# First 1024 rows of an adjacency pass in four sets of 256, one bank of sums each

### What is the reference?

```python
x = layernorm(x + (x + adj @ x))                # layer 0; x is 4096 x 128 f32, adj 4096 x 4096 int32
def layer(h, w_self, w_neigh):
    return relu(h @ w_self.T + (adj @ h) @ w_neigh.T)
h = layer(x, w_self_0, w_neigh_0)
h = layer(h, w_self_1, w_neigh_1)
out = layernorm(x + h)
```

### What does the change do?

The first 1024 rows are worked as four sets of 256 rows (two row tiles), the other 3072 as six sets of 512. A chunk of a narrow set holds eight source tiles by two row tiles, so a narrow set takes four chunks; each of the four has a bank of sums of its own. The adjacency of these rows is laid out accordingly on the host. The steps behind a set (statistics, turn, small products, split) move with the sets, and `HELD_AT` gets a new list, keyed by chunk number, in which a block of a narrow set has half the source tiles. The scale of x is found alone and that of layer 0's product later; x is split in units of 4, 4, 8, 8 and 8 tiles instead of eight units of 4, all of them by the third or fourth cast; the weights are asked for after chunk 3 instead of 7; from set 1 on TensorE multiplies VectorE's half of a chunk first, and it waits for each half's cast by itself.

```diff
+LOOP_FROM = 4 * WIDE
 HELD = 5
-EARLY = 2
-ACT_TILES = 2
 EPS = 1e-5
 ONE_BITS = 0x38383838
 PIECE = TILES * GW // 8
 PIECES = 2 * GROUPS - 1
-C_STATS, C_STD, C_NORM, C_TURN, C_COPY, C_SMALL, C_SPLIT, C_SELF, C_COPY_RT = 0, 1, 1, 1, 2, 2, 3, 4, 7
+SETS = (2, 2, 2, 2, 4, 4, 4, 4, 4, 4)
+SET_FIRST = tuple(sum(SETS[:u]) for u in range(len(SETS)))
+LAST_SET = len(SETS) - 1
+NARROW_SETS = 4
+PER_TILE = NCHUNK // TILES
+SPLIT_CHUNKS = PER_TILE * SET_FIRST[NARROW_SETS]
+STEPS = ("sums", "std", "norm", "turn", "copy", "small", "split", "self", "copy_rt")
+STEPS_AT = [dict(zip(STEPS, (0, 1, 1, 1, 2, 2, 3, 3, 4)))] + [dict(zip(STEPS, (0, 0, 1, 1, 2, 2, 3, 3, 4)))] * (
+    NARROW_SETS - 1) + [dict(zip(STEPS, (0, 1, 1, 1, 2, 2, 3, 4, 7)))] * (len(SETS) - NARROW_SETS)
 HELD_AT = {
-    (1, 5): ((0, 0),), (1, 6): ((1, 0),),
-    (2, 1): ((2, 0),), (2, 4): ((0, 1),), (2, 5): ((1, 1),),
-    (3, 0): ((2, 1),), (3, 1): ((3, 0),), (3, 2): ((3, 1),), (3, 5): ((0, 2),), (3, 6): ((1, 2),),
-    (4, 0): ((2, 2), (3, 2)), (4, 1): ((4, 0),), (4, 4): ((4, 1),), (4, 5): ((0, 3),), (4, 6): ((1, 3),),
-    (5, 0): ((2, 3), (3, 3)), (5, 1): ((4, 2),), (5, 4): ((4, 3),), (5, 6): ((0, 4),),
-    (6, 0): ((1, 4), (2, 4)), (6, 1): ((3, 4),), (6, 4): ((4, 4),),
-    (7, 0): ((1, 5), (2, 5)), (7, 4): ((4, 5),),
+    8: ((0, 0),),
+    12: ((0, 1),), 13: ((1, 0),), 15: ((1, 1),),
+    17: ((0, 2),), 19: ((1, 2),), 21: ((0, 3),), 22: ((1, 3),),
+    24: ((2, 0),), 25: ((2, 1), (2, 2)), 30: ((2, 3),), 31: ((0, 4),),
+    33: ((1, 4), (2, 4)), 41: ((3, 0), (3, 1), (3, 2)),
+    48: ((3, 3),), 49: ((3, 4),), 55: ((0, 5),), 57: ((1, 5), (2, 5)),
 }
+X_UNITS = ((0, 4), (4, 8), (8, 16), (16, 24), (24, 32))
+SCALE_SPREAD_AT = 5
 LAST = GROUPS - 1
+WEIGHTS_AT = 3
+READY_TO_TURN, READY_TO_SMALL = 6, 8
...
+def set_chunk(u):
+    return PER_TILE * SET_FIRST[u]
+def set_of(n):
+    return max(u for u in range(len(SETS)) if set_chunk(u) <= n)
+def group_sets(g):
+    return [u for u in range(len(SETS)) if SET_FIRST[u] // GT == g]
+def sources(n):
+    u = set_of(n)
+    width = CW // (SETS[u] * P)
+    c = n - set_chunk(u)
+    return range(c * width, (c + 1) * width)
+def steps_at(n, step):
+    return [u for u in range(LAST_SET) if set_chunk(u + 1) + STEPS_AT[u][step] == n]
...
+        def sums1(u):
+            first, banks = (0, 2) if SETS[u] == GT else ((0, 1, 6, 7)[u], 1)
+            return ps[:, first:first + banks, :].rearrange("p b (t c) -> p (b t) c", t=2)
...
-                sp.dma_start(slot(n), adj_t[n]).then_inc(adj_in[n], 16)
-            with sp.Fori(0, NARROW_AT // WIDE - 1) as r:
+                sp.dma_start(slot(n), adj_narrow[n]).then_inc(adj_in[n], 16)
+            for n in range(WIDE, LOOP_FROM):
+                sp.wait_ge(cast_act, n - WIDE + 1)
+                sp.wait_ge(cast_dve, n - WIDE + 1)
+                sp.dma_start(slot(n % WIDE), adj_narrow[n] if n < SPLIT_CHUNKS else adj_t[n]).then_inc(adj_in[n % WIDE], 16)
+            with sp.Fori(LOOP_FROM // WIDE - 1, NARROW_AT // WIDE - 1) as r:
...
             act.wait_ge(scale_ready, 1)
             split_x(0)
-            for n in range(1, EARLY):
+            split_x(1)
+            cast(1)
+            split_x(2)
+            split_x(3)
+            cast(2)
+            split_x(4)
+            for n in range(3, NCHUNK):
                 cast(n)
-            for s in range(GROUPS):
-                for c in range(CHUNKS):
-                    if s == 0 and c:
-                        split_x(c)
-                    n = s * CHUNKS + c
-                    if n >= EARLY:
-                        cast(n)
-                    if n == CHUNKS - 1:
-                        act.dma_start(wn0t_sb[:], wn0_t).then_inc(w_in, 16)
-                        act.dma_start(ws0t_sb[:], ws0_t).then_inc(w_in, 16)
...
-            def spread_peaks(count, n):
+            def spread_peaks(bank, n):
                 pe.wait_ge(apart_ready, n)
-                pe.matmul(ps[:, MB, 0:count * P], ones[:], apart(n)[:, 0:count, :].rearrange("p k i -> p (k i)"),
-                          start=True, stop=True).then_inc(spread, 1)
-            def pass1_chunk(s, c):
-                for block_ in held_at.get((s, c), ()):
+                pe.matmul(ps[:, bank, 0:P], ones[:], apart(n), start=True, stop=True).then_inc(spread, 1)
+            def act_casts(n):
+                pe.wait_ge(cast_act, n + 1)
+            def dve_casts(n):
+                pe.wait_ge(cast_dve, n + 1)
+            def pass1_chunk(n):
+                for block_ in held_at.get(n, ()):
                     pass2_block(*block_)
-                pe.wait_ge(cast_act, s * CHUNKS + c + 1)
-                pe.wait_ge(cast_dve, s * CHUNKS + c + 1)
-                if s == 0:
-                    pe.wait_ge(x_lo, c + 1)
-                elif c == 0 and s > 1:
-                    pe.wait_ge(pass1_read, 1 if s == 2 else s)
-                for j in range(c * GT, (c + 1) * GT):
-                    for t in range(GT):
-                        mm = pe.matmul(sums1(s)[:, t, :], a8[:, s, j, t * P:(t + 1) * P], xparts[:, j, :],
-                                       start=(j == 0 and t % 2 == 0), stop=(j == TILES - 1), skip_group_check=True)
-                if c == CHUNKS - 1:
+                u, js = set_of(n), list(sources(n))
+                half = len(js) // 2
+                first_chunk, last_chunk = js[0] == 0, js[-1] == TILES - 1
+                if first_chunk and u >= NARROW_SETS:
+                    pe.wait_ge(pass1_read, 2 if u == NARROW_SETS else u)
+                lo = SET_FIRST[u] % GT
+                by_act, by_dve = (js[:half], act_casts), (js[half:], dve_casts)
+                order = (by_act, by_dve) if u == 0 else (by_dve, by_act)
+                for mine, casts in order:
+                    casts(n)
+                    for j in mine:
+                        if u == 0 and any(j == first for first, _ in X_UNITS):
+                            pe.wait_ge(x_lo, sum(first <= j for first, _ in X_UNITS))
+                        for t in range(SETS[u]):
+                            mm = pe.matmul(sums1(u)[:, t, :], a8[:, SET_FIRST[u] // GT, j, (lo + t) * P:(lo + t + 1) * P],
+                                           xparts[:, j, :], start=(first_chunk and j == order[0][0][0] and t % 2 == 0),
+                                           stop=(last_chunk and j == order[1][0][-1]), skip_group_check=True)
+                if last_chunk:
                     mm.then_inc(pass1_done, 1)
-            def turn_x1(s):
...
+            def pass2_block(g, v):
+                pe.wait_ge(g0_lo, v + 1)
+                first = held_first[g] == (g, v) if g < HELD else v == 0
+                last = held_last[g] == (g, v) if g < HELD else v == LAST_SET
+                end = SET_FIRST[v] + SETS[v]
+                for j in range(SET_FIRST[v], end):
                     for part in range(2):
                         mm = pe.matmul(ps[:, acc_bank(g), :], gparts[:, j, part * D:(part + 1) * D], a8[:, g, j, :],
-                                       start=(first and j == jg * GT and part == 0),
-                                       stop=(last and j == jg * GT + GT - 1 and part == 1))
+                                       start=(first and j == SET_FIRST[v] and part == 0),
+                                       stop=(last and j == end - 1 and part == 1))
...
-            for b in ready[:4]:
+            spread_peaks(MB, 1)
+            for n in range(NCHUNK):
+                pass1_chunk(n)
+                if n == SCALE_SPREAD_AT:
+                    spread_peaks(5, 2)
+                for u in steps_at(n, "turn"):
+                    turn_x1(u)
+                for u in steps_at(n, "small"):
+                    neighbour_product0(u)
+                for u in steps_at(n, "self"):
+                    self_product0(u)
+            ready = [b for b in held_rest if b[1] < LAST_SET]
+            for b in ready[:READY_TO_TURN]:
                 pass2_block(*b)
-            turn_x1(GROUPS - 1)
-            for b in ready[4:6]:
+            turn_x1(LAST_SET)
+            for b in ready[READY_TO_TURN:READY_TO_SMALL]:
                 pass2_block(*b)
-            neighbour_product0(GROUPS - 1)
-            for b in ready[6:]:
+            neighbour_product0(LAST_SET)
+            for b in ready[READY_TO_SMALL:]:
                 pass2_block(*b)
-            self_product0(GROUPS - 1)
+            self_product0(LAST_SET)
             for g in range(GROUPS):
                 if g < HELD:
-                    pass2_block(g, GROUPS - 1)
+                    pass2_block(g, LAST_SET)
                     if g >= 2:
                         small_products1(g - 2)
                     continue
                 if g == HELD:
-                    pe.wait_ge(pass1_read, GROUPS)
...
-            set_apart((0, 1), 1)
+            set_apart(0, 1)
             cast(0)
-            make_scales(0, 2, 1)
+            make_scale(0, MB, 1)
             split_x_lo(0)
```

(264 more changed lines are left out.)

34 lines of the change are left out of this document (11 added, 23 removed).

### What did one profiled run look like?

One profiled execution on the slowest core, in us unless ns is written; L12 is line 12 of the kernel. 1 busy time (PEld: TensorE's weight loads), 2 busy tenths in 40 slices (PEclk: granted clock), 3 DMA queues, 4 the chain that ended last, 5 costly groups with the idle time before them and its releaser, 6 DMA issues.

```text
span 398.5 us, 7167 instructions
## 1 busy us (share of the span) xinstructions
PE 372.3 (93%) x2840; PEld 280.1 (70%) x2840; DVE 236.2 (59%) x686; ACT 112.7 (28%) x165; POOL 0.9 (0%) x8
## 2 busy tenths in 40 slices
PE   0596899999999999999999999999999999999993
PEld 0485677767676676877754765455988888888883
DVE  4756336253431633336384547936359999999985
ACT  3663435427143162352501320014101000000010
POOL 0000000000000000000000000000000000000000
PEclk9999999999999999999999999999999999999998
DMA  7999999999899689795600000002030000000000
GB/s 295 423 419 417 421 420 419 422 396 365 340 339 389 266 323 416 285 371 214 246 22 5 2 0 2 0 2 85 22 107 28 2 28 26 29 2 26 29 34 22
DMA packets 13424, 76.28 MB, mean 191 GB/s; under 512 B 1488, under 2 KB 2512, under 8 KB 4944
## 3 DMA queue, kind: packets, MB, share of 16 engines
q1 hardware_dynamic: 11664, 73.41, 46.4%
q10 hardware_dynamic: 1728, 2.43, 1.7%
HBM read 71.63 MB, written 4.19 MB: 190 GB/s over the span
## 4 chain that ended last, share of the span: by engine, by line
PE 86%; DMA 8%; DVE 3%; ACT 1%; issue 1%; SPq 0%; ACTq 0%; DVEq 0%
PE ps L518 28%; PE ps L586 27%; PE ps L482 23%; PE ps L535 4%; DMA w1t_sb<-in_w_t 3%; DMA stage<-in_adj_t 3%; PE ps L502 2%; PE ps L509 2%; DMA rows<-in_x 2%; PE ps L493 1%; PE ps L608 1%; DVE a L703 1%; DVE xparts L711 1%; PE ps L466 0%; DVE gparts L753 0%
## 5 line engine op out<-in xcount | busy, mean ns | idle before, releaser
L482 PE MATMUL ps<-xparts,a 128*128 128x256 f16 x1024 | 121.3, 275 | 7.5 <-ACT a L339 5.2
L482 PEld LDWEIGHTS ps<-xparts,a 128*128 128x128 fp8e4 x1024 | 100.5, 99 | 29.4 <-ACT a L339 9.5
L518 PE MATMUL ps<-a,gparts 128*128 128x512 fp8e4 x512 | 116.4, 379 | 0.0
L586 PE MATMUL ps<-stage,a 128*128 128x256 f16 x992 | 109.1, 273 | 0.3 <-DVE rows L892 0.3
L586 PEld LDWEIGHTS ps<-stage,a 128*128 128x128 fp8e4 x992 | 97.0, 98 | 12.0 <-DVE rows L892 0.6
L518 PEld LDWEIGHTS ps<-a,gparts 128*128 128x128 f16 x512 | 50.0, 98 | 55.5 <-issue 2.9
L339 ACT ACTIVATE a<-stage 128x1024 fp8e4<-128x1024 int32 x42 | 43.4, 1050 | 18.9 <-DMA stage<-in_adj_t 18.9
L892 DVE SCALAR_TENSOR_TENSOR rows<-ps,inv,rows 128x128 f32<-128x128 f32 x124 | 43.1, 347 | 5.3 <-PE ps L586 5.2
L443 ACT ACTIVATE std<-mv,cols 128x1 f32<-128x1 f32 x32 | 9.4, 295 | 98.0 <-DVE mv L905 98.0
L703 DVE CAST a<-stage 128x1024 fp8e4<-128x1024 int32 x42 | 28.1, 686 | 11.0 <-DMA stage<-in_adj_t 10.8
L694 DVE TENSOR_TENSOR stage<-stage,a 128x2048 uint32<-128x2048 uint32 x14 | 32.1, 2290 | 0.2
(11 more groups left out here) (70 smaller groups left out, 207.7 us busy)
## 6 DMA issues: line engine op xcount, KB each, us to landing
stage<-in_adj_t SPq DMA_DIRECT2D x42, 1024.0 KB, 9.1
a<-in_adj_t SPq DMA_DIRECT2D x22, 1024.0 KB, 10.2
rows<-in_x SPq DMA_DIRECT2D x4, 512.0 KB, 5.7
x_dram<-rows ACTq DMA_DIRECT2D x8, 256.0 KB, 4.5
xparts<-x_dram SPq DMA_DIRECT2D x2, 1024.0 KB, 4.9
out<-rows SPq DMA_DIRECT2D x7, 256.0 KB, 2.0
out<-rows SPq DMA_DIRECT2D x4, 64.0 KB, 1.6
w1t_sb<-in_w_t ACTq DMA_DIRECT2D x1, 128.0 KB, 12.3
```

The source lines that it names most:

```text
L482: mm = pe.matmul(sums1(s)[:, t, :], a8[:, s, j, t * P:(t + 1) * P], xparts[:, j, :], start=(j == 0 and t % 2 == 0), stop=(j == TILES - 1), ...
L518: mm = pe.matmul(ps[:, acc_bank(g), :], gparts[:, j, part * D:(part + 1) * D], a8[:, g, j, :], start=(first and j == jg * GT and part == 0 ...
L586: mm = pe.matmul(ps[:, P3_BANKS[t % 4], part * 2 * D:(part + 1) * 2 * D], a8[:, t // GT, j, (t % GT) * P:(t % GT + 1) * P], g1parts[:, j, ...
```

### What were the times without the change?

| | |
|---|---|
| median of 3 runs | 400.53 us (400.3 to 400.81) |
| the profiled execution | 400.39 us, its span 398.5 us |
| TensorE matmul busy | 372.3 us (93%) |
| VectorE busy | 236.2 us (59%) |
| ScalarE busy | 112.7 us (28%) |
| DMA of the adjacency and x queue | 73.41 MB, 46.4% of 16 engines' span |

### What was predicted before the run?

The adjacency stream bounds pass 1: 68.4 MB from 10 us at 421 GB/s takes 162.5 us, last chunk near 172.5; adding 2 and about 2 gives 176.7. Against 177.9 that gains 1.2 us: 399.3 us, range 395.8 to 402.5.

### Faster or slower?

The edit cost 2.3% of the run time.

| | before | after |
|---|---|---|
| median | 400.61 us (6 runs, 400.3 to 400.81) | 409.53 us (6 runs, 407.32 to 412.35) |
| profiled execution / its span | 400.39 / 398.5 us | 408.17 / 406.2 us |
| end of the last product of pass 1 | 200.4 us | 186.5 us |
| PE matmul busy | 372.3 us | 372.1 us |

The changed kernel is slower: ratio 1.0228, 95% interval 1.0203 to 1.0252. The forecast was 399.3 us.

A forecast was written before the change was run, and what follows sets the result against it.

The forecast's parts named there:

- The accounting of work: TensorE in pass 1: 25.9 us of blocks instead of 48.4, so the kernel's end moves by pass 1's end less 177.9.
- the stream of chunks as what sets the end of pass 1: Pass 1: adjacency transfers at 421 GB/s set its end, last chunk near 172.5 us, end near 176.7, 1.2 us of gain.
- The strongest case for slower: Pass 1: delayed casts idle TensorE unrepaid; three slots and x1's stores hold it to 180.5, kernel 403.1 us; slower 0.23.
- the earlier scale and the narrow first sets gain little: Early pass 1: earlier scale, smaller first sets and filled early gaps shorten no stream of transfers, so nothing added.
- the interleaved blocks hold the transfers back: Later in pass 1, kernel before: TensorE's interleaved blocks hold transfers back, 333 GB/s.
- the earlier request of the weights removes a stall: Pass 1: the weights' earlier load removes a stall, but in the stage the stream bounds; nothing added.

### Why was the prediction wrong?

**What the change did.** The kernel went from 400.6 to 409.5 us because the new list of pass-2 blocks leaves TensorE idle at each handover of the sums' banks from one wide set to the next. Between the last chunk of a set and the first of the next, VectorE has to read the sums out of the banks that the next set writes: 0.76 and 0.70 us, with about 0.1 us of signalling. The old list put one or two blocks (1.73 us each) in front of that first chunk of each group from group 3 on (groups counted from 0; chunks 24, 32, 40, 48 and 56), and the wait was hidden. The new list has none there at three of the five handovers and half a block (0.86 us) at the other two. TensorE waited 6.1 us for this in five places, 1.56 us where nothing stood in front and 0.70 where half a block did.

**What shows it.** With the very same blocks moved so that at least 1.73 us of them stood in front of each of these first chunks, the wait was gone, pass 1 ended 7.1 us earlier (179.4 instead of 186.5) and the kernel took 401.2 us instead of 409.5. The five waits of 6.1 us, and 0.17 us for each restart (16 products took 1.92 us right after a wait, 1.75 otherwise), make 7.0 us, just what the spans differ by (406.2 against 399.2). With the whole old list the changed kernel took 398.6 us and TensorE waited 0.4 us from 61 us to the end of pass 1. The short list alone, put into the kernel before, made it slower by 12.3 us (412.7 us, 6.6 us of waits on the sums).

**The granted clock and the scatter.** The medians of the changed kernel and of the one with moved blocks differ by 8.4 us, more than the 7.0 of the waits. Four of the changed kernel's six runs had a lower mean granted clock, but only four of the ten with moved blocks. At 0.997 and 0.998 the two kernels took 407.3 to 408.2 and 400.6 to 401.2 us, 6.9 us apart; at 0.992 to 0.994 they took 409.1 to 412.4 and 402.4 to 403.8. Both kept traces are from runs at 0.997, so where the clock fell in the others is not shown. The trace of the changed kernel with the whole old list (mean 0.992) shows one such place: TensorE stood 3.4 us for the weights, worked for under 2 us, and was then granted half its clock, the 1.2 GHz level, from about 35 to 38.5 us. From the first product behind the weights to the next set's turn it took 7.9 us; the changed kernel's trace has 6.2 us for the same work, so that stretch cost an estimated 1.7 us. The changed kernel's slowest run lost more than that, so the rest of its scatter stays open.

**The accounting of work held within 0.9 us.** The prediction said that the end of the kernel moves by the end of pass 1 less 177.9 us, the point at which 22.5 us of blocks left for later are just made up. For the changed kernel that gives 186.5 - 177.9 = +8.6 us, and its span grew by 7.7. For the moved blocks it gives +1.5 (span +0.7), for the short list in the kernel before +13.0 (span +12.9).

**The failed step: the stream of chunks as what sets the end of pass 1.** The prediction let the transfers alone set it: the last chunk landed at 172.5 us, pass 1 done by 176.7. It assumed that TensorE, with less to do, would keep pace with the transfers wherever its work stood. Pass 1 ended 9.8 us later, at 186.5 us, and the last chunk was cast, as it landed, only at 183.3. TensorE runs in a fixed order; its gaps at the handovers held back the products, with them VectorE's reads and the next casts, and so the slots. VectorE stood 18.6 us for the ends of sets between 61 us and the end of pass 1, and 8.5 us with the blocks moved; the transfers fell to 385 and 393 GB/s between 100 and 140 us. With the blocks moved they ran at 420 to 422 there, the rate that the prediction took for granted, and the end of pass 1 was then 179.4 us, 2.7 from its estimate. Even then TensorE had almost nothing to spare: from 61 us to the end of pass 1 it was busy for 115.6 of 118.4 us, and the last chunk landed at 176.7 us, 4.2 later than forecast. So from 61 us on what TensorE stands comes back, nearly whole, at the end of pass 1, and the sum behind the forecast had no term for such waits. Two of its sums are slightly off (its terms add up to 176.5 us, not 176.7, and the small products to 15.3, not 15.4), which changes nothing here.

**The size of the slow case.** The strongest case for slower was priced at 403.1 us, for casts delayed by three slots and by the stores of x1. That idle time is not repaid when the filling is short did happen. But 7.0 us of it came from the handovers of the sums' banks, which that case does not name. Delayed casts, which it does name, made TensorE wait 2.1 us in five places behind the splits and 0.6 us behind a store of x1 from 61 us on. That pass 1 ended at 179.4 us with the handovers covered, near its 180.5, does not confirm its causes. The three slots stayed with the blocks moved, where from 155 us to the end of pass 1 TensorE waited once, 0.42 us behind a split. The diff had the place in it: the old list has entries at the first chunk of groups 3 to 7, the new one has none at chunks 32, 40 and 56.

**What was right or harmless.** That the earlier scale and the narrow first sets gain little held: with the old list back, all of them together were worth 1.9 us in the medians (398.6 against 400.5 us) and 3.3 us by the one run at a mean clock of 0.999. That the interleaved blocks hold the transfers back held too: from 100 to 140 us these ran at 322 and 346 GB/s with the old list in the changed kernel, at 422 and 420 with its own blocks moved. That the earlier request of the weights removes a stall did not hold: it moved it. The weights landed 12.9 us after the last request at 20.1 us, and TensorE waited 3.0 us for them, 1.1 before; this lies before 35 us, where casts wait for chunks as well, and what it costs at the end was not measured.

**What stays behind the split.** Once in each wide set from 80 us on, five times in all, TensorE waits for a cast that stands behind the split of the neighbour product: ScalarE's and VectorE's part of the split and the cast take 0.70, 0.75 and 0.61 us. TensorE has a chunk to multiply in the meantime and stands for 0.42 us of it, 0.59 with the restart. The five cost an estimated 2.9 us, with moved blocks as well. From 61 us on the kernel before had such a wait once (0.51 us at 92.7 us). Whether the kernel with moved blocks would come below 400 us without them is not shown, as no run took them away.

**Banks.** The Trainium skill, page "Perfetto Trace Analysis", section "Matmuls", advises that independent groups of products rotate through different PSUM banks, so that reading one out overlaps the next one's products. The trace agrees: wide sets reuse one pair of banks and wait 1.56 us where no other work stands between; the narrow sets have a bank each and show no such wait. The same page's section "Optimization Strategy" says that a gap that keeps recurring can mean too little buffer space for the next tile, here the sums' banks; blocks that use other banks fill it as well, as the run with moved blocks shows.

### What carries over to other kernels?

Where filler work hides a fixed handover, its place can be worth more than its amount: here the same 25.9 us of blocks cost or saved 7 to 8 us by standing behind or in front of the first chunk of five sets, while the old list, with 22.5 us more of blocks, gave 2.6 us beyond that (398.6 against 401.2). Before counting a stage as bound by its transfers, look at each point where a queue in fixed order waits for another engine (a bank handed over, a cast behind a split), and put work that needs neither in front of it. A shorter list of fillers is not free because the work is done later: the span moves by what idles, and averages over the stage do not show that.

### What did the runs show that was not expected?

- A small transfer behind the full stream took several times as long. The four stores of x1 of the narrow sets (128 KB each) took 6.9 to 8.6 us from issue to landing, the slowest at 40.6 us, where the stream ran at 421 GB/s; the last store (256 KB), with the stream over, took 2.0 us. ScalarE waited for stores with its casts behind it, 13.4 us in five waits, of which four (12.8 us) were for the stores of the narrow sets:

```profile
ACT rows L424 <- DMA x_dram<-rows: 13.4, 5, 4.3
```

  TensorE lost 1.55 us to the longest of these at 49 to 51 us. The Trainium skill, page "DMA: Bandwidth & Descriptors", section "Issuing engines are not separate DMA queues", says that transfers asked for by different engines share the same 16 DMA engines and interleave there. The times to landing agree with that (7.8 us at most for 256 KB beside the stream, 2.0 with the stream over).
- The weights took about as long when asked for at 20 us (12.9 us) as at 30 us (12.3 us), with the stream near full rate both times.
